# Attention in 16 slots a turn: paired weighing, free slots beside it, v first, and a small PSUM bank used two slots apart

### What does this kernel compute?

```python
x = layernorm(x + attn_a(x))                # 16 heads of 4, no mask, on the left 64 columns
nx = layernorm(x) * ln1_w + ln1_b
x1 = x + attn_b(nx)                         # 16 heads of 8, causal
x = layernorm(x1 + moe8_top2(layernorm(x1) * ln2_w + ln2_b))   # routed experts
x = layernorm(x + attn_c(x))                # 16 heads of 8, causal
x = layernorm(x + moe16_top4(x))

def attn(x):                                # per sequence and head
    s = q @ k.T * scale                     # causal layers: only keys up to the query
    p = exp(s - max(s)); return (p @ v / p.sum(-1)) @ Wo + bo
```

### Which lines change?

Exponentials get a place for each of the 16 heads instead of 8. The weighings of groups 0 and 1 stand together in slot 13, those of 2 and 3 together in slot 5 (before: slots 9, 13, 2, 5). In the causal layers the scores for the maximum stand in slots 0 to 4 and 6 to 12 (before 2 to 13), and the maximum is turned and added to the queries in slot 14 of the same turn (before in slot 0 of the next); v is projected ahead of q and k. Layer a keeps its 16 scores and q and k ahead of v. Routing's transposes and logits, and the statistics and scaling of the output norm, move into the next turn; one more turn drains the pipeline of a stage without routing. In c, statistics and scaling of the mixture move apart. Of the diff, cut to its core:

```diff
-        self.probs = sb("probs", [P, 2 * WG, 2 * S])
+        self.probs = sb("probs", [P, H, 2 * S])
...
-        self.at = SLOTS_FULL if not causal else SLOTS_NORM if norm_out else SLOTS
+        self.at = SLOTS if causal else SLOTS_FULL
...
-    "weigh": (9, 13, 2, 5),
-    "turn_max": 0, "turn_x": 2, "project_qk": 4, "turn_out": 7, "project_v": 6, "stack_k": 9, "turn_norm": 11, "stack_q": 12, "project_out": 14,
-    "copy_x": 2, "copy_hi": 4, "copy_out": 5, "copy_v": 6, "copy_k": 9, "copy_norm": 11, "copy_q": 12,
-    "shift": 0, "split_lo": 5, "divide": 7, "in_stats": 8, "in_norm": 11, "add_out": 14, "norm_out": 15,
-    "add_bias": 2}
-SLOTS_NORM = {**SLOTS, "turn_norm": 10, "copy_norm": 10, "project_out": 12, "add_out": 13, "stack_q": 13, "copy_q": 13,
-              "turn_out": 6, "divide": 6, "stack_k": 8, "copy_k": 8,
-              "project_v": 7, "copy_v": 7}
-ROUTE = {"stats": 1, "norm": 3, "turn": 15, "logits": 0, "rank": 1, "place": 8, "index": 9, "send": (15, 3, 5, 7)}
-POOL_C = {"more": 1, "gather": (3, 5, 7, 11), "rstd": 9, "residual": 15}
-SLOTS_FULL = {**SLOTS_NORM, "turn_max": 1, "shift": 1, "turn_x": 1, "copy_x": 1}
+    "max": (0, 1, 2, 3, 4, 6, 7, 8, 9, 10, 11, 12),
+    "weigh": (13, 13, 5, 5),
+    "turn_max": None, "turn_max_now": 14, "turn_x": 4, "project_v": 5, "project_qk": 6, "turn_out": 7, "stack_k": 10, "turn_norm": 12, "stack_q": 12,
+    "project_out": 15,
+    "copy_x": 4, "copy_v": 5, "copy_out": 5, "copy_hi": 6, "copy_k": 10, "copy_norm": 12, "copy_q": 13, "in_norm": 8, "norm_out": 13,
+    "shift": None, "shift_now": 14, "split_lo": 7, "divide": 8, "in_stats": 5, "add_out": 15, "out_stats": 9,
+    "in_rstd": 7, "in_scale": 9, "out_rstd": 11, "add_bias": 11}
+SLOTS_FULL = {**SLOTS, "max": tuple(range(16)), "turn_max": 1, "turn_max_now": None, "shift": 1, "shift_now": None,
+              "turn_x": 2, "copy_x": 2, "project_qk": 4, "copy_hi": 4, "split_lo": 5, "project_v": 6, "copy_v": 6,
+              "divide": 7, "stack_k": 9, "copy_k": 9, "turn_norm": 10, "copy_norm": 10, "copy_q": 12, "project_out": 12, "add_out": 13,
+              "out_stats": 5, "out_rstd": 6, "norm_out": 8, "add_bias": 2}
+ROUTE = {"stats": 13, "rstd": 14, "norm": 15, "turn": 1, "logits": 3, "rank": 3, "place": 10, "index": 11, "send": (15, 1, 3, 5)}
+POOL_C = {"more": 1, "gather": (3, 5, 9, 15), "residual": 7, "rstd": 14}
...
-    drained = total + 2 if route else total
+    drained = total + 2 if route else total + 1
...
+                    if s == mx.at("turn_max_now"):
+                        turn_max(mx)
...
                     if s == prep.at("project_qk"):
                         pe.wait_ge(xt_copied, prep.counted(1, 1))
+                        if prep.layer.v_first:
+                            pe.wait_ge(v_copied, prep.counted(1, 1))
...
                     if s == prep.at("project_v"):
-                        pe.wait_ge(lo_ready, prep.counted(1, 1))
+                        pe.wait_ge(xt_copied, prep.counted(1, 1))
+                        if not prep.layer.v_first:
+                            pe.wait_ge(lo_ready, prep.counted(1, 1))
...
-                if positive(count := b.counted(NWG, h // WG - 1)):
+                if positive(count := b.counted(NWG, h // WG - 3)):
                     act.wait_ge(weighed, count)
...
+                    if s == mx.at("shift_now"):
+                        shift_queries(mx)
...
-                    if mixing_of.there() and mixing_of.layer.combine and s == 7:
+                    if mixing_of.there() and mixing_of.layer.combine and s == 5:
                         mix(mixing_of)
+                    if mixing_of.there() and mixing_of.layer.combine and s == 13:
+                        dve.wait_ge(mixed, mixing_of.local().counted(1, 1))
                         norm_stats(mixing_of.local(), m.mixture, m.stats_in, m.mean_var_in, m.var_eps_in, in_stats, in_aggr, in_eps, in_normed)
...
-                        if norm_out:
-                            dve.wait_ge(summed, tail.counted(1, 1))
-                            norm_stats(tail.local(), m.y, m.stats, m.mean_var, m.var_eps, stats_done, aggr_done, eps_done, y_done)
+                    if s == done.at("out_stats") and done.layer.norm_out:
+                        dve.wait_ge(summed, done.counted(1, 1))
+                        norm_stats(done.local(), m.y, m.stats, m.mean_var, m.var_eps, stats_done, aggr_done, eps_done, y_done)
```

More of the change, by code:

```diff
@@ L251, in __init__ @@
         self.KM = len(self.max_ops)
-        self.MAX_FROM = (H - self.KM) // 2
+        self.v_first = self.at["project_v"] < self.at["project_qk"]
         self.EW = S + P if causal else 2 * S
@@ L321, in attention_stage @@
     total = batches + 3 + lag
-    drained = total + 2 if route else total
-    sent = total + 3 if route else total
+    drained = total + 2 if route else total + 1
+    sent = total + 3 if route else total + 1
     first = 10 if any(layer.route or layer.combine for layer in layers) else 7
@@ L531, in mask_heads @@
                 pool.tensor_tensor(m.carry[:], m.neg_half[:], m.neg_half[:], ALU.add)
-                place = h % (2 * WG)
-                blocks = m.probs[:, place:place + 2, :].rearrange("p h (k q) -> p h k q", k=2)[:, :, :, 0:P]
+                blocks = m.probs[:, h:h + 2, :].rearrange("p h (k q) -> p h k q", k=2)[:, :, :, 0:P]
                 pool.affine_select(blocks, blocks, pattern=[[0, 2], [0, 2], [1, P]], compare_op=ALU.is_ge, fill=0.0, base=0,
@@ L569, in step @@
                 mx, ex, tail = t.back(1 + lag), t.back(2 + lag), t.back(3 + lag)
-                rt1, rt2, rt3, mixing_of = t.back(4 + lag), t.back(5 + lag), t.back(6 + lag), t.back(lag - 1)
+                rt1, rt2, rt3, done, mixing_of = t.back(4 + lag), t.back(5 + lag), t.back(6 + lag), t.back(4 + lag), t.back(lag - 1)
                 if t.opens() and t.n > 0:
@@ L580, in step @@
                         mask_heads(ex, s - 5)
-                    if s == t.at("in_stats") and t.layer.norm_in:
+                    if s == t.at("in_rstd") and t.layer.norm_in:
                         scale_and_shift(t.local(), m.var_eps_in, m.mean_var_in, m.rstd_in, m.shift_in, in_eps, in_rstd)
-                    if s == t.at("in_norm") and t.layer.norm_in:
+                    if s == t.at("in_scale") and t.layer.norm_in:
                         pool.wait_ge(in_normed, t.local().counted(NT, NT))
@@ L587, in step @@
                         pool.tensor_tensor(xn, xn, t.layer.wide[:, 1:2, :].to_broadcast([P, NT, D]), ALU.mult).then_inc(in_scaled, 1)
-                    if t.there() and t.layer.norm_in and s == t.at("in_norm") + 2:
+                    if t.there() and t.layer.norm_in and s == t.at("in_scale") + 2:
                         xn = m.x_norm[:, t.r]
@@ L602, in step @@
                         pool.tensor_tensor(m.x_res[:, mx.r], m.x_norm[:, mx.r], mx.layer.wide[:, 0:1, :].to_broadcast([P, NT, D]), ALU.add).then_inc(bias_added, 1)
-                    if rt1.there() and rt1.layer.route and s == ROUTE["stats"] + 1:
+                    if rt1.there() and rt1.layer.route and s == ROUTE["rstd"]:
                         scale_and_shift(rt1.local(), m.var_eps_rt, m.mean_var_rt, m.rstd_rt, m.shift_rt, rt_eps, rt_rstd)
@@ L612, in step @@
                         pool.tensor_tensor(res, res, tail.layer.wide[:, 0:1, :].to_broadcast([P, NT, D]), ALU.add).then_inc(bias_added, 1)
-                    if s == tail.at("add_out") and tail.layer.norm_out:
-                        scale_and_shift(tail.local(), m.var_eps, m.mean_var, m.rstd, m.shift, eps_done, rstd_done)
+                    if s == done.at("out_rstd") and done.layer.norm_out:
+                        scale_and_shift(done.local(), m.var_eps, m.mean_var, m.rstd, m.shift, eps_done, rstd_done)
             run_layers(pool, step, first, layers, sent)
@@ L638, in weigh @@
                         if causal and kt == 1:
-                            rhs, q0 = m.probs[:, h % (2 * WG), S:S + P], P
+                            rhs, q0 = m.probs[:, h, S:S + P], P
                         else:
-                            rhs, q0 = m.probs[:, h % (2 * WG), kt * S:kt * S + S], 0
+                            rhs, q0 = m.probs[:, h, kt * S:kt * S + S], 0
                         ins = pe.matmul(ps_out[STRIP * g:STRIP * g + STRIP, group // SHARE, q0:S], lhs, rhs, start=(kt == 0 and group % SHARE == 0),
@@ L705, in stack, with turn_rows @@
                 ins.then_inc(done, 1)
-            def turn_rows(rt1):
-                b = rt1.local()
+            def turn_rows(rt2):
+                b = rt2.local()
                 pe.wait_ge(rt_normed, b.counted(NT, NT))
@@ L749, in step @@
                         pe.wait_ge(sel_loaded[0], 16)
-                    if mx.there() and 0 <= s - mx.layer.MAX_FROM < mx.layer.KM:
-                        score_for_max(mx, s - mx.layer.MAX_FROM)
+                    if mx.there() and s in mx.layer.at["max"]:
+                        score_for_max(mx, mx.layer.at["max"].index(s))
```

(52 more changed lines are left out.)

### Where does the old version spend its time?

One profiled execution on the slowest core, in us unless ns is written; L12 is line 12 of the kernel. 1 busy time (PEld: TensorE's weight loads), 2 busy tenths in 40 slices (PEclk: granted clock), 3 DMA queues, 4 the chain that ended last, 5 costly groups with the idle time before them and its releaser, 6 DMA issues. The chain is left out here.

```text
span 1578.5 us, 31028 instructions
## 1 busy us (share of the span) xinstructions
PE 1344.0 (85%) x9441; PEld 978.0 (62%) x9441; DVE 1130.5 (72%) x2653; ACT 867.2 (55%) x1670; POOL 598.1 (38%) x1087
## 2 busy tenths in 40 slices
PE   4899999989999999459997388889998469999997
PEld 2677677667777676336775266666666346666665
DVE  3787788757887778359997277777776167777775
ACT  1677777666666665347775146666665243333332
POOL 5010111235777676734342656667754200000000
PEclk9999999999999999769999599999999579999999
DMA  6333341122222221134453422222211120000100
GB/s 211 121 95 98 101 128 34 41 48 48 60 60 60 60 54 45 40 107 134 140 152 92 115 53 56 60 62 62 53 41 25 48 93 1 21 21 22 32 14 13
DMA packets 113930, 107.27 MB, mean 68 GB/s; under 512 B 21328, under 2 KB 93328, under 8 KB 113552
## 3 DMA queue, kind: packets, MB, share of 16 engines
q1 hardware_dynamic: 105600, 89.89, 20.6%
q0 software_dynamic: 4672, 11.54, 2.4%
q10 hardware_dynamic: 3536, 4.34, 0.8%
HBM read 47.40 MB, written 37.36 MB: 54 GB/s over the span
## 5 line engine op out<-in xcount | busy, mean ns | idle before, releaser
L979 DVE TENSOR_REDUCE ab_neg_max<-ab_ps_max 128x2 f32<-128x512 f32 (+1 forms) x448 | 299.5, 687 | 96.1 <-PE ab_ps_max L678 60.8
L850 ACT ACTIVATE ab_probs<-ab_ps_exp 128x512 f32<-128x512 f32 (+1 forms) x512 | 271.3, 543 | 112.7 <-PE ab_ps_exp L658 56.3
L678 PE MATMUL ab_ps_max<-k_blocks,ab_q_stack 128*128 128x512 f32 x448 | 211.9, 475 | 24.4 <-DMA k_blocks<-ab_k_stack 16.6
L660 PE MATMUL ab_ps_exp<-ab_q_shift,k_blocks 128*128 128x256 f32 x768 | 204.6, 322 | 4.6 <-ACT ab_probs L850 4.5
L979 DVE TENSOR_REDUCE c_neg_max<-c_ps_max 128x2 f32<-128x512 f32 (+1 forms) x192 | 128.0, 687 | 57.0 <-PE c_ps_max L683 29.5
L1561 ACT ACTIVATE e_hidden<-e_ps_h 128x512 f32<-128x512 f32 (+1 forms) x104 | 62.0, 597 | 180.4 <-PE e_ps_h L1447 158.0
L660 PEld LDWEIGHTS ab_ps_exp<-ab_q_shift,k_blocks 128*128 128x128 f32 x768 | 144.4, 192 | 20.6 <-ACT ab_probs L850 7.0
L850 ACT ACTIVATE c_probs<-c_ps_exp 128x384 f32<-128x384 f32 x256 | 120.9, 487 | 64.1 <-PE c_ps_exp L658 59.9
L678 PEld LDWEIGHTS ab_ps_max<-k_blocks,ab_q_stack 128*128 128x128 f32 x448 | 85.5, 192 | 64.6 <-DVE ab_neg_max L979 38.9
L1424 POOL TENSOR_TENSOR e_rstd<-e_var_eps,e_neg_half 128x4 f32<-128x4 f32 x8 | 8.1, 1010 | 307.4 <-DVE e_var_eps L1640 307.4
L1475 PE MATMUL e_ps_y<-e_scaled,e_w_out 128*128 128x512 f32 (+1 forms) x208 | 107.4, 599 | 10.6 <-DVE e_scaled L1772 10.6
(11 more groups left out here) (338 smaller groups left out, 3520.3 us busy)
## 6 DMA issues: line engine op xcount, KB each, us to landing
routing_slots_x<-ab_zeros SPq DMA_DIRECT2D x64, 284.0 KB, 3.2
e_w_raw<-in_r_weights SPq DMA_DIRECT2D x23, 514.5 KB, 4.2
k_blocks<-ab_k_stack SPq DMA_DIRECT2D x64, 128.0 KB, 2.6
k_blocks<-c_k_stack SPq DMA_DIRECT2D x64, 128.0 KB
e_x_in<-routing_slots_x SPq DMA_DIRECT2D x23, 256.0 KB, 2.6
routing_slots_y<-e_y_rows SPq DMA_DIRECT2D x23, 256.0 KB, 2.0
k_blocks<-ab_k_stack SPq DMA_DIRECT2D x128, 32.0 KB, 2.0
after_stage<-ab_y_out SPq DMA_DIRECT2D x32, 128.0 KB
```

Of the source, the lines that this page charges most:

```text
L660: ins = pe.matmul(bank[:, kt * S:kt * S + S], keys, m.q_shift[:, b.r, G, :], start=(kt == 0), stop=True, skip_group_check=True)
L678: ins = pe.matmul(bank, queries, blocks, start=True, stop=not causal, skip_group_check=True)
L850: act.activation(m.probs[:, h % (2 * WG), 0:b.layer.EW], ps_exp[:, h % 2, 0:b.layer.EW], ACT.Exp, scale=SCALE).then_inc(exp_done, 1)
L979: dve.tensor_reduce(m.neg_max[:, qt, GH * G + heads.start:GH * G + heads.stop], ps_max[:, n % 2, :].rearrange("p (h k) -> p h k", h=nh), A ...
```

### How fast was the old version?

| | us |
|---|---|
| median of 3 runs | 1579.47 (1578.2 to 1582.94) |
| profiled execution, its own time | 1580.25 |
| its span in the trace | 1578.5 |

### What did the forecast say?

The prediction took TensorE's in-order stream, busy over 90% of each stretch, to bound the attention turns. Its terms, 24 + 30 - 8 - 4 = 42 us, of which 36 taken, gave 1543 us, range 1517 to 1570 us.

### Faster or slower?

Slower: a run takes 0.53% more time than it did.

The changed kernel takes 1587.36 us (median of 6, 1584.51 to 1591.52) against 1578.33 us for the kernel before in the same runs: a ratio of 1.0053, 95% interval 1.0037 to 1.0069, so 9 us slower. The profiled execution has a span of 1584.9 us, 6.4 us more than before.

What follows compares the result with a forecast made beforehand.

Steps and rivals of the forecast that it cites:

- layer b: Attention turns of layer b: removed stops and paired weighings gain 1.5 us a turn, 24 us over 16 turns.
- layer c with its last turn: Layer c gains 1.9 us a turn, 30 us over 16; its last turn, output norm later, costs some 4 us.
- layer a: Layer a: key blocks land later than the first score wants; 0.5 us more a turn after paired weighing, 8 us lost.
- held back for new waits: Of the summed gain of 42 us only 36 us was taken, since removed stops bring the next wait forward.
- The pairs of weighings: Every layer: weighing two groups back to back saves a ramp of about 0.1 us twice a turn.
- The three stops that were to go: TensorE's stops in a layer b turn: 0.70 us routing sum, 0.33 us logits, 0.51 us low parts; 1.3 of 1.54 us goes.
- The other side of the prediction: Keys late in all three layers, 2 us in each of 48 turns, eat 54 us of gains: about 1590 us; slower 0.09.

### Why was the prediction wrong?

**The outcome.** Predicted were 1543 us, 1517 to 1570 us, faster. Measured were 1587.36 us, 0.53% slower than before. The main cause is layer a: each of its turns grew by 1.3 us, 19.3 us over 15 turns, because the copy of the stacked k ends later. With layer a alone, but for its output norm, back in its old slots the kernel took 1568.69 us, 0.8% less than before. Term by term, from the two traces:

| term of the sum | forecast, us | measured, us |
|---|---|---|
| layer b | -24 | +1.1 |
| layer c with its last turn | -30 + 4 | -21.3 |
| layer a | +8 | +19.3 |
| change from a to b, end of the first stage | not in the sum | +6.6 |
| held back for new waits | +6 | |

The measured terms add up to 5.7 us; the two traces differ by 6.4 us. Two steps failed. The gain of layer b did not come: 25 us, the largest part of the miss of 42 us. The loss of layer a was 11 us larger than forecast, and without these 11 us the kernel would be some 5 us faster than before and not slower. Layer a comes first here, since runs tried it; what is said of b was read from the traces.

**The first step that failed: the price of k being late in layer a.** The prediction said that stacking k a slot later would cost 0.5 us a turn, 8 us in all. The mechanism was named and its size was wrong, by a factor of 2.4. The turn of layer a is a loop: first score for the maximum, ..., k stacked, k copied, eight DMA issues of 0.6 to 0.7 us in a row, landing, first score of the next turn. For ten turns of each trace I took the time from the first score to the end of the copy of k and from there to the next first score (medians, us; each column is a median of its own, so sums can be off by 0.1 to 0.2):

| kernel | first score to k copied | k copied to first score | turn of a | whole, us | ratio to before |
|---|---|---|---|---|---|
| before | 10.37 | 6.76 | 17.20 | 1578.33 | 1 |
| changed | 11.81 | 6.70 | 18.54 | 1587.36 | 1.0053 |
| changed, norm scaling of a behind the copy of k | 11.14 | 6.68 | 17.91 | 1578.25 | 0.9985 |
| changed, norm statistics too | 11.14 | 6.64 | 17.89 | 1582.68 | 1.0014 |
| changed, norm late, division and k one slot earlier | 10.87 | 6.72 | 17.62 | 1575.56 | 0.9963 |
| changed, only k one slot earlier | 11.60 | 7.00 | 18.68 | 1584.18 | 1.0010 |
| changed, weighings of a apart (one in front of k) | 13.70 | 6.70 | 20.46 | 1607.72 | 1.0168 |
| changed, a in its old slots but for the norm | 10.80 | 6.79 | 17.87 | 1568.69 | 0.9919 |

The turn is the sum of the first two columns by the way they are measured; what makes it a loop is that the first score waits for the key blocks, and while it does, the median of the second column stays at 6.6 to 6.8 us and the turn follows the first. With k alone a slot earlier the first score hardly waited for them, the second column was 7.00 us and other stops set the turn. In the kernel before the loop was already closed: a wait for the key blocks stood there in most turns.

The prediction set the end of the last issue (212.07 us) beside the first score (213.58 us) as if the 1.51 us between them were room; but in both kernels the first score starts 1.5 to 1.7 us after the last issue in nearly every turn, also where it waits for the key blocks, so this is the time of landing, and there was no slack to soften the lateness.

What work in front of the copy costs depends on whether the copy waits for it: 0.87 us of scaling on ScalarE cost 0.67 us, about 1.0 us of statistics on VectorE nothing, and a weighing of 1.0 us on TensorE 1.9 us, with a lower clock.

The landing fits the Trainium skill, "DMA: Bandwidth & Descriptors", section "Anatomy of one DMA — SWDGE (gpsimd) path": a DMA has a fixed cost of about 2 us, whatever it moves. It states this for transfers that GpSimd issues, and these are SyncE's. The profile of this case has a median of 2.0 us from issue to landing for these 32 KB; the eight issues of one turn, 5.1 to 5.6 us in a row, are the larger part.

**What was overlooked: ScalarE in front of the copy.** The prediction counted the slot of stacking and not what its copy must wait for on ScalarE. The change moved the scaling of the output norm (0.87 us) into slot 8 of layer a, just ahead of the copy of k in slot 9. The copy started 1.31 us after the stacking where it had been 0.70 us. With the scaling moved to slot 11 and nothing else, the kernel was back at the time of before (ratio 0.9985, 0.9968 to 1.0002, where the changed kernel has 1.0053): of what was tried alone this is the largest piece, about half of the 1.3 us a turn. The rule that bears on it is in the Trainium skill, "PSUM — Partial Sum Buffer", section "Engine vs sequencer instructions": ScalarE's queue is strict first in, first out. The trace agrees: k was stacked at 202.62 us and lay there until 203.46 us.

**The pairs of weighings.** The prediction gave them 0.1 us of saved ramp twice a turn. From the start of a weighing to the next product, layer a has 1.00 us for 16 products before and 1.86 us for 32 after, 0.14 us saved a pair. Layer b has 0.79 us for 16, and 32 took 1.73 us (497.23 to 498.96 us) in one pair of a turn and 1.51 us in the other: nothing saved in sum. Apart in layer a, they made the kernel slower, 1607.72 us, but one of them then stood ahead of the stacking of k, which tries two things at once. What shows that the pairs were not the main cause is the kernel that kept them and got 0.9 of the 1.3 us a turn back. Whether they cost a little of their own stays open: with the pairs kept and norm, division and k in good slots the turn was 17.62 us, with the weighings apart and k early 17.87 us but the norm's statistics in the way, and before 17.20 us. No run had the old slots and the old norm with pairs.

**The second step that failed, layer b: a gain of 24 us expected, none measured.** The prediction counted 1.3 of the 1.54 us of stops a turn as gained, and 0.2 us for the pairs. The three stops that were to go did go. But a turn in the middle of the layer went from about 20.6 to 20.5 us, and the 15 turns together from 307.4 to 308.5 us, since four new stops, 1.35 us together, took their place: v ahead of q and k means that q and k wait 0.49 us for VectorE to take v out of the shared bank, copies of k and q stop TensorE for 0.20 and 0.25 us, and a score for the maximum 0.41 us. The step took a stop that vanishes for time that is gained, without pricing what the new neighbours wait for; it set aside only 6 us of the whole sum for that.

**Layer c: 30 us less 4 us for its last turn expected, 21.3 us measured.** The number came near in part by luck. The mechanism held in the turns at less than half its size: stops of 2.65 us were taken for those of every turn, but they belong to two turns, the 1.08 to 1.54 us for an exponential stood in five of fifteen, and all stops together were 2.2 us a turn over ten turns. The waits for exponentials are gone, those for the maximum shrank from about 1.0 us to 0.40 and 0.34 us, that for the copy of q from 0.79 to 0.25 us. From the first to the sixteenth projection of q and k this gives 11.3 us, 0.75 us a turn where 1.9 us was forecast. The other 10 us came at the ends of the stage, above all at its last turn, which was to cost 4 us; there the old kernel had a stop of 2.58 us followed by a granted clock of 0.60 and 0.72 in two stretches of 10 us, and the new one has 1.00.

**The drain of the first stage.** The prediction did not look at it. With the statistics of routing in slot 13, behind the indexing of the sequence before in slot 11, the last two sequences run one after the other, 9.0 us apart (last product of one placement to that of the next: 683.24 to 692.24 us) where it was 4.96 us before (659.57 to 664.53 us). From the last score for an exponential to the last product it took 5.5 us more. This was read from the two traces and not tried alone. The other side of the prediction, keys late in all layers by 2 us a turn and 1590 us, came near the time by luck: keys were late in layer a alone, by 1.3 us, and its own sum (96 us lost, 54 us gained) gives about 1620 us and not 1590 us.

### What carries over to other kernels?

A software pipeline has a loop wherever this turn's result feeds the next turn's first step through a DMA; measure it as one length (first use to copy, copy to next use) and see whether its first use waits in every turn. If it does, work that the copy must wait for costs up to its full time in every turn (0.87 us on ScalarE, in the queue of the copy, cost 0.67 us), while work that it does not wait for may cost nothing. Work moved behind the copy can delay the next one in the same queue, as the late norm of layer a did to layer b's copy of q. When slots are moved, price the new neighbours of each producer on its own engine, not only the stops that vanish from the engine that bounds.

### What was not expected of the hardware?

Some stops of about 2 us of TensorE were followed by a lower granted clock. With the weighings of layer a apart, TensorE waited 2.04 us for the key blocks, and the granted clock of the 2 us that followed was 0.50 (1.2 of 2.4 GHz), of the next 2 us 0.67; a product of 512 columns took 0.79 us in place of 0.50 us. In the changed kernel, past its first turns, one turn of layer a had such a wait, and its turn took 20.39 us in place of about 18.4; after the wait of 1.65 us, two stretches of 2 us have 1.00. The length of the stop alone does not tell: with the norm scaling of a behind the copy of k a stop that was also of 1.65 us (up to 97.35 us) was followed by 0.73 and 0.50, and with the weighings apart one of 2.73 us (up to 60.55 us) by 1.00. What decides stays open. Timeline and stretches of the changed kernel:

```profile
191.30 0.49 PE L679 MATMUL ab_ps_max<-k_blocks,ab_q_stack 128*128 128x512 f32 x1 [1.99 <-DMA k_blocks<-ab_k_stack]
```

```profile
190.00:192.00 2.00, 0.70 (x4) 0.67 (x5) 0.54 (x3) 0.00 (x0) 0.00 (x0) 1.00 0.56 153
192.00:194.00 2.00, 2.00 (x11) 1.83 (x9) 1.81 (x3) 1.02 (x2) 0.00 (x0) 0.53 1.04 389
194.00:196.00 2.00, 2.00 (x11) 1.86 (x11) 1.41 (x3) 1.33 (x4) 0.00 (x0) 0.61 0.83 246
196.00:198.00 2.00, 2.00 (x21) 1.53 (x23) 1.32 (x2) 1.81 (x5) 0.72 (x1) 1.00 0.00 0
```

So with the weighings apart the part of the loop up to the copy of k grew by 1.9 us (11.81 to 13.70 us) for 1.0 us of work put into it; the lower clock, which stood in its first 4 us in the turns shown, can account for most of the rest.
